# K of each graph turned through symmetric scores instead of by TensorE, one slot later, with new orders on the engines

### What does this kernel compute?

```python
z_l, z_g, v = x @ W_lang.T, x @ W_grav.T, x @ W_V.T
zn = z_l / max(norm(z_l), EPS)
A_l = max(zn @ zn.T, 0) * not_eye                  # symmetric
A_g = exp(-max(sq + sq.T - 2 * z_g @ z_g.T, 0) / (2 * sigma**2)) * not_eye   # symmetric
K_l = (A_l * adj) / max(rowsum(A_l * adj), EPS)    # rows scaled
K_g = (A_g * adj) / max(rowsum(A_g * adj), EPS)
K = w_l * K_l + (1 - w_l) * K_g
x = layernorm(x + (K @ v) @ W_O.T)
x = layernorm(x + W1.T @ x + bias)                 # W1 = adj * adj, inside each graph
```

### Which lines change?

The scores and the Gaussian are symmetric, so the turned K is the same matrix with the coefficients along the columns and the turned mask. The coefficients of graph g are turned by VectorE, written to DRAM and read back spread over the partitions; VectorE then builds the turned K from them, and ScalarE and VectorE split it straight from SBUF. TensorE's turn of K goes away in the loop (not in the drain). On VectorE, `k_mix`, `k_full` and the masking of the norms (one pass each) and `l_edges_by_row` give way to `links`, `l_degree`, `scale_g`, `scale_l`, `k_sum`, `k_masked` and `turn_coef`. Orders change: TensorE does K v of m-2 after the scores, the first projection and the W1 product of m-3, where it came first; VectorE adds x and takes the low part of the values later in its slot. The unused split of W1 in the set-up goes away, and a turned adjacency is loaded and masked.

```diff
+        coef_turned = sb("coef_turned", [P, 2, 32])
+        coef_rows = sb("coef_rows", [P, 2, P])
...
@@ sync
+                if 1 <= m < END:
+                    sp.wait_ge(coef_turn, m)
+                    sp.dma_start(coef_dram[(m - 1) % 2]..., coef_turned[0:P:32, :, :]).then_inc(coef_out, 16)
                 if m < END:
                     sp.wait_ge(block_turned, m + 1)
                     sp.dma_start(norm_dram[m % 2], norm_turned[0:P:32, m % 2, :]).then_inc(norm_out, 16)
...
+                if 1 <= m < END:
+                    sp.wait_ge(coef_out, 16 * m)
+                    if m >= 2:
+                        sp.wait_ge(k_set, m - 1)
+                    sp.dma_start(coef_rows[:, :, :], coef_dram[(m - 1) % 2]....partition_broadcast(P)).then_inc(coef_in, 16)
                 if m < END:
                     sp.wait_ge(norm_out, 16 * (m + 1))
-                    if m >= 2:
-                        sp.wait_ge(edges_l, m - 1)
+                    if m >= 1:
+                        sp.wait_ge(link_set, m)
@@ tensor
             for m in range(END):
-                if m >= 2:
-                    mix_values(m - 2)
                 score(m)
                 project_ahead(m, 0)
                 if m >= 3:
                     aggregate(m - 3)
+                if m >= 2:
+                    mix_values(m - 2)
                 project_ahead(m, 1)
                 turn_scores(m)
-                if m >= 1:
-                    turn_k(m - 1)
                 if m + 1 < END:
                     pe.wait_ge(v_lo, m + 1)
                     values(m + 1).then_inc(v_mm, 1)
@@ scalar
             for m in range(END):
                 p_copy(m)
                 if m >= 2:
-                    centred_high(m - 2)
-                v_high(m)
-                if m >= 2:
-                    square_1(m - 2)
-                hu_high(m, 0)
+                    kt_high(m - 2)
                 lower(m)
                 if m >= 4:
                     y_out(m - 4)
-                hu_high(m, 1)
-                if m >= 1:
-                    kt_high(m - 1)
-                distance_exp(m)
+                hu_high(m, 0)
+                v_high(m)
                 if m >= 3:
                     square_2(m - 3)
+                if m >= 2:
+                    centred_high(m - 2)
+                hu_high(m, 1)
+                if m >= 2:
+                    square_1(m - 2)
+                distance_exp(m)
@@ vector
+            def links(g):
+                p = g % 2
+                dve.wait_ge(norm_in, 16 * (g + 1))
+                dve.wait_ge(turned, g + 1)
...
+                dve.scalar_tensor_tensor(edges[:, p, 0, :], s_bank(g)[:, 0:P], 0.0, norm_cols[:, :],
+                                         ALU.max, ALU.mult).then_inc(link_set, 1)
+
+            def l_degree(g):
...
+                dve.scalar_tensor_tensor(edges[:, p, 1, :], edges[:, p, 0, :], 0.0, mask[:, :],
+                                         ALU.max, ALU.mult, accum_out=degree[:, p, 0:1]).then_inc(edges_l, 1)
+
+            def turn_coef(g):
...
+                dve.transpose(coef_turned[:, :, :].rearrange("p k n -> p (k n)"),
+                              coef[:, g % 2, :].unsqueeze(2).broadcast_to([P, 2, 32])).then_inc(coef_turn, 1)
+
+            def scale_g(g):
+                dve.wait_ge(coef_in, 16 * (g + 1))
...
+                dve.scalar_tensor_tensor(kmix[:, :], gauss_tile(g)[:, :], 1.0, coef_rows[:, 1, :],
+                                         ALU.min, ALU.mult).then_inc(g_scaled, 1)
+
+            def scale_l(g):
...
+                dve.scalar_tensor_tensor(edges[:, p, 0, :], edges[:, p, 0, :], inv_norm[:, p:p + 1], coef_rows[:, 0, :],
+                                         ALU.mult, ALU.mult).then_inc(l_scaled, 1)
+
+            def k_sum(g):
...
+                dve.tensor_tensor(kmix[:, :], kmix[:, :], edges[:, g % 2, 0, :], ALU.add).then_inc(mix_l, 1)
+
+            def k_masked(g):
...
+                dve.tensor_tensor(kmat[:, :], kmix[:, :], mask_t[:, :], ALU.mult).then_inc(k_set, 1)
...
             for m in range(END):
                 if m >= 2:
-                    add_x(m - 2)
+                    scale_g(m - 2)
                 if m >= 1:
-                    l_edges_by_row(m - 1)
+                    links(m - 1)
+                if m >= 2:
+                    scale_l(m - 2)
+                if m >= 1:
+                    l_degree(m - 1)
+                if m >= 2:
+                    k_sum(m - 2)
                 if m >= 3:
                     w1s_low(m - 3)
+                if m >= 2:
+                    k_masked(m - 2)
+                if m >= 1:
+                    invert(m - 1)
                 diagonals(m)
                 if m >= 1:
-                    invert(m - 1)
+                    turn_coef(m - 1)
+                if m >= 2:
+                    kt_low(m - 2)
+                split_ht(m + C)
+
+                if m >= 3:
+                    add_bias(m - 3)
+                turn_norm(m)
+                if m >= 2:
+                    add_x(m - 2)
                 v_low(m)
-                if m >= 1:
-                    k_mix(m - 1)
-                    k_full(m - 1)
-                turn_norm(m)
-                split_ht(m + C)
+                hu_low(m, 0)
                 if m >= 2:
                     centred_low(m - 2)
-                if m >= 3:
-                    add_bias(m - 3)
-                hu_low(m, 0)
-                if m >= 1:
-                    kt_low(m - 1)
                 hu_low(m, 1)
                 g_edges(m)
```

More of the change, by code:

```diff
@@ L44, with build @@
 WARM_UP = 6
-def build(nc, xt_d, x_d, adj_d, wlang_d, wgrav_d, wv_d, wot_d, gate_d, sigma_d, bias_d, out_d):
+def build(nc, xt_d, x_d, adj_d, adjt_d, wlang_d, wgrav_d, wv_d, wot_d, gate_d, sigma_d, bias_d, out_d):
     B, N, D = x_d.shape
@@ L82, in build @@
         kt = sb("kt", [P, 2, 2, P], F32R)
-        w1 = sb("w1", [P, 2, P], F32R)
         w1s = sb("w1s", [P, 2, P], F32R)
@@ L99, in build @@
         norm_turned = sb("norm_turned", [P, 2, 32])
-        norm_cols = sb("norm_cols", [P, 2, P])
+        norm_cols = sb("norm_cols", [P, P])
+        coef_turned = sb("coef_turned", [P, 2, 32])
+        coef_rows = sb("coef_rows", [P, 2, P])
         half_sq = sb("half_sq", [P, 2])
@@ L123, in build @@
         mask = sb("mask", [P, P])
+        mask_t = sb("mask_t", [P, P])
         w1f = sb("w1f", [P, 2, P])
@@ L138, in build @@
         w_in = [sem(f"w_in{k}") for k in range(3)]
-        adj_in, small_in = sem("adj_in"), sem("small_in")
+        adj_in, adjt_in, small_in = sem("adj_in"), sem("adjt_in"), sem("small_in")
         xt_in = [sem(f"xt_in{c}") for c in range(C)]
@@ L150, in build @@
         gate_exp, gate_ops = sem("gate_exp"), sem("gate_ops")
-        w1_sum, w1_hi, w1_lo = sem("w1_sum"), sem("w1_hi"), sem("w1_lo")
+        w1_sum = sem("w1_sum")
         ht_hi, ht_lo = sem("ht_hi"), sem("ht_lo")
@@ L163, in build @@
         end_var1, end_var2, end_rstd2 = (sem(f"end_{what}") for what in ("var1", "var2", "rstd2"))
+        coef_turn, coef_out, coef_in = sem("coef_turn"), sem("coef_out"), sem("coef_in")
+        link_set, l_scaled, g_scaled = sem("link_set"), sem("l_scaled"), sem("g_scaled")
         over_norm, gauss_exp = sem("over_norm"), sem("gauss_exp")
@@ L172, in build @@
         var_set, rstd_set, shift_set, y_set = sem("var_set"), sem("rstd_set"), sem("shift_set"), sem("y_set")
+        coef_dram = nc.dram_tensor("coef_scratch", [2, 2, P], F32, kind="Internal").ap()
         norm_dram = nc.dram_tensor("norm_scratch", [2, C, 32], F32, kind="Internal").ap()
@@ L257, in s_bank, with gauss_tile @@
             return {END: setup_ps, END + 1: hu_ps[0], END + 2: hu_ps[1], END + 3: s_ps[0]}.get(g, s_ps[g % 2])
+        def gauss_tile(g):
+            return adj if g < END and g % 2 else gauss
         def p_tile(g):
@@ L295, in _ @@
             sp.dma_start(adj[:, :], adj_d).then_inc(adj_in, 16)
+            sp.dma_start(mask_t[:, :], adjt_d).then_inc(adjt_in, 16)
             sp.dma_start(gate, gate_d.partition_broadcast(P)).then_inc(small_in, 16)
@@ L326, in _ @@
             for m in range(B + 4):
+                if 1 <= m < END:
+                    sp.wait_ge(coef_turn, m)
+                    sp.dma_start(coef_dram[(m - 1) % 2].rearrange("k (c n) -> c k n", c=C),
+                                 coef_turned[0:P:32, :, :]).then_inc(coef_out, 16)
                 if m < END:
@@ L331, in _ @@
                     load_chunk(m + 2 * C)
+                if 1 <= m < END:
+                    sp.wait_ge(coef_out, 16 * m)
+                    if m >= 2:
+                        sp.wait_ge(k_set, m - 1)
+                    sp.dma_start(coef_rows[:, :, :], coef_dram[(m - 1) % 2].rearrange("k n -> (k n)").partition_broadcast(P)).then_inc(coef_in, 16)
                 if m < END:
                     sp.wait_ge(norm_out, 16 * (m + 1))
-                    if m >= 2:
-                        sp.wait_ge(edges_l, m - 1)
```

(137 more changed lines are left out.)

1 line of the change is left out of this document (removed).

### What does the profiler show before the change?

How to read it: one execution, slowest core, us unless ns; L and a number is a source line. 1 busy time by engine, 2 the same in 40 slices (tenths; PEclk the granted TensorE clock), 3 DMA queues, 4 the chain that set the end, 5 groups by cost and what they waited for, 6 DMA issues and landing times.

```text
span 1178.7 us, 21731 instructions
## 1 busy us (share of the span) xinstructions
PE 1167.7 (99%) x6062; PEld 993.4 (84%) x6062; DVE 899.5 (76%) x3112; ACT 850.0 (72%) x1954; POOL 504.5 (43%) x1559
## 2 busy tenths in 40 slices
PE   9999999999999999999999999999999999999997
PEld 8888888888888888888888888888888888888885
DVE  5477777777777777787777777777777787777786
ACT  5467777777777777777777777776776776776767
POOL 0334444444444444444444444434434444434446
PEclk9999999999999999999999999999999999999999
DMA  5213223223223223223223223223223223223222
GB/s 191 82 58 111 88 90 115 88 94 111 88 93 111 89 92 113 88 92 113 89 90 114 88 90 110 93 89 114 89 89 116 89 88 116 88 88 114 81 80 71
DMA packets 77000, 114.79 MB, mean 97 GB/s; under 512 B 9552, under 2 KB 25552, under 8 KB 76880
## 3 DMA queue, kind: packets, MB, share of 16 engines
q1 hardware_dynamic: 76880, 113.41, 29.1%
HBM read 79.76 MB, written 33.62 MB: 96 GB/s over the span
## 4 chain that ended last, share of the span: by engine, by line
PE 97%; DMA 1%; SPq 1%; DVE 0%; POOL 0%; issue 0%; ACT 0%; POOLq 0%
PE v_ps L402 29%; PE hu_ps L388 20%; PE s_ps L442 15%; PE hu_ps L392 12%; PE kv_ps L431 7%; PE l_ps L458 7%; PE s_ps L422 2%; PE s_ps L477 1%; DMA xt<-xt_dram 1%; PE s_ps L402 0%; PE hu_ps L442 0%; PE s_ps L376 0%; SPq L297 0%; POOL rstd L1178 0%; PE setup_ps L388 0%
## 5 line engine op out<-in xcount | busy, mean ns | idle before, releaser
L402 PE MATMUL v_ps<-vo_w,ht 128*128 128x512 f32 x1512 | 376.8, 398 | 0.0
L402 PEld LDWEIGHTS v_ps<-vo_w,ht 128*128 128x128 f32 x1512 | 274.6, 188 | 52.2
L388 PE MATMUL hu_ps<-ht,u_hi 128*128 128x512 f32 x1016 | 274.4, 392 | 0.0
L388 PEld LDWEIGHTS hu_ps<-ht,u_hi 128*128 128x128 f32 x1016 | 182.9, 189 | 31.4
L442 PEld LDWEIGHTS s_ps<-hu,ht 128*128 128x128 f32 x1500 | 196.3, 191 | 9.7
L442 PE MATMUL s_ps<-hu,ht 128*128 128x256 f32 x1500 | 199.5, 283 | 0.0
L392 PE MATMUL hu_ps<-ht,u_lo 128*128 128x512 f32 x635 | 186.4, 391 | 0.0
L933 DVE SCALAR_TENSOR_TENSOR work<-kv_ps,xn 128x512 f32<-128x512 f32 x124 | 85.8, 692 | 128.9 <-PE kv_ps L431 128.9
L776 DVE TENSOR_TENSOR hu<-hu_ps,hu 128x512 fp32r<-128x512 f32 x254 | 173.1, 682 | 3.1 <-ACT hu L602 3.1
L626 ACT ACTIVATE hu<-hu_ps 128x512 fp32r<-128x512 f32 x248 | 147.8, 596 | 3.2 <-PE hu_ps L392 3.1
L685 ACT ACTIVATE w1s<-w1f,rstd 128x128 fp32r<-128x128 f32 x125 | 50.3, 402 | 131.3 <-POOL rstd L1118 131.2
(11 more groups left out here) (233 smaller groups left out, 1984.6 us busy)
## 6 DMA issues: line engine op xcount, KB each, us to landing
xt<-xt_dram SPq DMA_DIRECT2D x128, 256.0 KB, 3.7
xn<-x_dram SPq DMA_DIRECT2D x128, 256.0 KB, 3.9
out_dram<-rows SPq DMA_DIRECT2D x128, 256.0 KB, 3.2
norm_cols<-norm_scratch SPq DMA_DIRECT2D x124, 64.0 KB, 2.9
norm_scratch<-norm_turned SPq DMA_DIRECT2D x124, 0.5 KB
xt<-w_lang_dram SPq DMA_DIRECT2D x4, 256.0 KB, 3.5
work<-w_grav_dram SPq DMA_DIRECT2D x1, 1024.0 KB, 7.9
xn<-w_v_dram SPq DMA_DIRECT2D x1, 1024.0 KB, 10.2
```

The source lines that it names most:

```text
L388: pe.matmul(ps[:, :], u_hi[:, kind, d, c, :], ht[:, 0, (m // C) % 2, d, :, :], start=(d == 0), stop=False)
L402: mm = pe.matmul(v_bank(m)[:, :], ht[:, a, (m // GROUP) % 2, c, m % GROUP, :], vo_w[:, b, c, :], start=(c == 0 and (a, b) == VALUE_PASSES[0]),
```

### What were the times without the change?

| What | Value |
|---|---|
| Median of 3 runs | 1180.47 us |
| Profiled execution, its own time | 1180.6 us |
| Its span | 1178.7 us |
| TensorE (PE) busy | 1167.7 us, 99% |
| VectorE (DVE) busy | 899.5 us, 76% |
| ScalarE (ACT) busy | 850.0 us, 72% |
| GpSimd (POOL) busy | 504.5 us, 43% |
| Granted TensorE clock | 0.999 |
| Chain that ended last | PE 97%; of it L422 (scores turned) 2%, L477 (K turned) 1% |
| One slot, K v to K v in the timeline | 601.41 to 610.27 us |

### What was predicted before the run?

TensorE, busy 99% of the span, was taken to set the time: 1180.5 less 13 for the turn of K, plus about 2.5 for occasional waits and the drain, gives 1170 us, 8 times in 10 between 1165 and 1190.

### Did it help?

The kernel now needs 1.2% more time.

The changed kernel takes 1194.47 us (median of 4 runs, 1192.93 to 1196.06) against 1180.42 us before (median of 4 runs): a ratio of 1.0119, 95% interval 1.0101 to 1.0138. It is 14 us slower. The profiled execution took 1192.9 us with a span of 1191.1 us, and the granted TensorE clock was 0.999, as before.

What follows compares the result with a forecast made beforehand.

Steps and rivals of the forecast that it cites:

- The turn costs 0.10 us, 13 us in all.: TensorE's turn of K: 0.10 us between weight loads in a slot, 13 us saved over about 124 slots.
- VectorE stays near 85%, so only an order can hurt.: VectorE, 76% busy in a slot of 8.86 us, gets about 0.7 us more, staying under TensorE's time.
- The values' bank, with a slack of 0.1 to 0.2 us.: Low part ends 2.2 us after K v, TensorE's other work takes some 2.4; every fourth slot may overrun.
- the strongest way to the slower side: Low part of the values comes 0.4 us late, TensorE waits 0.25 us a slot: 1198 us; slower at all, 0.26.
- The norms' round trip: 4.7 us and 3.5 us of passes, together 8.2 us against 8.75: it fits.: Norms' turning to arrival through DRAM, 4.7 us, plus VectorE's passes to the next turning, 3.5 us, fit the 8.75 us slot.
- the term of about 2.5 us for occasional waits and the drain: Added to the forecast sum: about 2.5 us lost to occasional waits and the drain.
- It fits, unless the added coefficient transfers delay it by half a microsecond.: Condition on the norms' round trip: it fits the slot unless the coefficient transfers delay it by half a microsecond.

### Why was the prediction wrong?

**What set the result.** Taking the turn of K off TensorE is worth 12.9 us: with nothing but that left out, the kernel before took 1166.9 us, against 1179.9 us timed beside it. The changed kernel took 1194.5 us, so the change gives back 27.5 us, most of it through one wait. The norms make a round trip through DRAM in each slot, and VectorE turns the next norms only after it has used the last ones and done the passes that stand between, among them the small passes of K that the change added. The time from the turning of norms to their use is called their trip here. With the same passes and the same transfers, but the scores divided by norms that had landed a slot earlier, so that nobody waits for the newest, the kernel took 1172.9 us. So 21.6 us of the 27.5 hang on the wait for the norms, and all else that the change brought, passes, orders and late coefficients, costs the other 6.0. TensorE feels it as a late K v: idle 35.5 us ahead of its weight loads, where it was 14.5 us before and 18.1 us without that wait.

**"The turn costs 0.10 us, 13 us in all."** Right: 12.9 us measured. In the changed kernel the median slot took 8.76 instead of 8.85 us.

**"VectorE stays near 85%, so only an order can hurt."** Right: 82%, and it was an order that hurt. The passes by themselves cost little: the run that kept them all, but waited for no new norms, took 6.0 us more than the kernel before with only the turn left out, and TensorE stood idle for 4.3 us of it ahead of K v's loads, in slots with late coefficients. The rest, 1.7 us, was not traced.

**"The values' bank, with a slack of 0.1 to 0.2 us."** The slack was sized well: in a slot of the changed kernel without a late arrival the low part of the values ran from 631.79 to 632.47 us and the values' weights were loaded at 632.65. But this was named as the strongest way to the slower side, at 1198 us, and it is not what happened: TensorE waited for the low part of the values 3 times, for 2.1 us in all. That 1198 lies near the measured 1194.5 is luck. Where TensorE waited, it waited for K, in one late slot at 612.02 us for 0.71 us.

**"The norms' round trip: 4.7 us and 3.5 us of passes, together 8.2 us against 8.75: it fits."** This is the step that failed, and with it the term of about 2.5 us for occasional waits and the drain, which came out at 27.5 us. Both sizes were near: the median trip was 4.7 us in the kernel before, and 5.1 us in the changed one, and the passes measured 3.60 us. What failed was to hold a median against a limit. The 2.9 us to landing is the median of 124 transfers whose range was 2.8 to 4.4 us in the kernel before. A loop that returns in each slot pays for every trip above its room and gets next to nothing back for those below. Before, the room was 6.0 us, because as little as 2.85 us of passes lay between the norms' use and the next turning, and a trip of 6.17 us passed almost unseen. The change made it 3.60 us, by new small passes ahead of the reading of the diagonals, from which GpSimd makes the next norms, and by moving the split of `ht` and the adding of the bias (1.20 us) ahead of the turning, where 0.60 us had stood. That cut the room to 5.16 us. Added up slot by slot from starts and landings, the trips of the kernel before exceed 5.16 us by about 9 us in all, in 26 slots, and those of the changed kernel by about 23 us, in 54 slots: near the 21.6 us that the wait for the norms costs.

**"It fits, unless the added coefficient transfers delay it by half a microsecond."** The condition was named and priced at nothing. With the coefficients' transfers done once only, and all else kept, the kernel took 1180.6 us: 14 us of the loss are what these transfers do to the norms' trip and to their own, and the other part, up to the 1166.9 us of the kernel with only the turn left out, is there without them. What the transfers change is the landing: the norms' read took 3.5 us or more 12 times in the kernel before, 27 times in the changed one, and 5 times with the coefficients' transfers done once only. What they hardly change is the issue: the read normally goes out 1.8 us after the turning, and it went out more than 0.2 us later than that 12 times before, 21 times after (once at 2.6 us, 613.08 to 615.65), and still 19 times without those transfers. The trips' excess over 5.16 us fell from about 23 to about 13 us with them gone. So an estimate from these sums is that 10 of the 14 us came through the norms and 4 through the coefficients' own late arrivals; they were not tried apart.

The Trainium skill, page "DMA: Bandwidth & Descriptors", section "Rules for kernel authors", advises to issue a DMA early and to wait on its semaphore late. The traces agree: in the kernel before VectorE came to the norms 5.3 us after their turning (597.58 to 602.91) and waited for them 12 times; in the changed one it comes to them after 4.2 us (622.44 to 626.60) and waits 111 times.

**Was it only the norms?** An order that put the passes on K first cut VectorE's wait for the norms from 89.9 to 10.0 us, and the kernel took 1206.6 us. There VectorE waited for ScalarE's copy of the scores (42.0 us in all), for the coefficients (41.3 us, 54 times) and for GpSimd (38.5 us, in each slot), and a slot took 8.83 us even where the coefficients came in time. So that run is no measure of the norms' share, and an order that has enough room for both trips was not found here.

### What carries over to other kernels?

Where a result makes a round trip in each pass of a loop (through DRAM, or through another engine) and the next trip starts behind the work on the last one, add up the loop: trip plus the work behind it, against the pass. Compare the slack with the spread of the trip, not with its median, since the late ones are paid for nearly in full. A change that frees 0.1 us on the busiest engine and adds 0.75 us to the work in such a loop, by new passes and by a new order, is judged by the loop, however idle the engine that runs them.

### What did the runs show of the hardware that was not expected?

Small transfers spread widely, and here more traffic on the queue went with more late ones: the 64 KB read landed after 2.8 to 4.4 us in the kernel before, with 12 of 124 at 3.5 us or more; the changed kernel, with a 128 KB read in each slot, had 27, and the same kernel with that read done once had 5. The median rose from 2.9 to 3.2 us in the run that read both sets and waited for no new norms. The Trainium skill, page "DMA: Bandwidth & Descriptors", section "Anatomy of one DMA — SWDGE (gpsimd) path", has a fit of 2.0 us plus the bytes over 436 GB/s, of a DMA's fixed and variable part; an estimate from it is 2.15 us for 64 KB. That is another issuing engine than here, and the trace's shortest, 2.8 us, decides.

One and the same GpSimd instruction took different times beside different VectorE passes. From the timelines of the kernel before and of the changed kernel, the power that gives the inverse norms. Before, VectorE's pass beside it is the low part of the values, which reads `v_ps` from PSUM and began at 605.24 us; after, it is the one of the first line:

```profile
605.40 0.57 POOL L1089 TENSOR_TENSOR inv_norm<-sq_floor,powers 128x1 f32<-128x1 f32 x1
```

```profile
602.11 0.68 DVE L812 SCALAR_TENSOR_TENSOR ht<-ht,xt 128x512 fp32r<-128x512 f32 x1
...
602.35 0.87 POOL L1186 TENSOR_TENSOR inv_norm<-sq_floor,powers 128x1 f32<-128x1 f32 x1
```

Beside a pass that reads one operand from PSUM it took 0.57 us, beside one with both operands in SBUF 0.87 us, and where it began together with the latter, in the run with the passes on K put first, 1.10 us (600.89, VectorE's pass at 600.88). The Trainium skill, page "SBUF — State Buffer", section "SBUF: two separate sides", states that a VectorE instruction with two SBUF inputs that starts first holds a port pair for its whole length, and that a GpSimd instruction that reads SBUF has to wait for it. These three durations agree: the instruction was 0.30 us longer when it began 0.24 us into the pass, and 0.53 us longer when it began 0.01 us into it. The GpSimd pass between the degrees and their reciprocals became longer too, a mean of 0.56 us (0.58 us at 610.41) against 0.32 us in the kernel before. It lies inside the loop of the norms, but in the late slot of the kernel before it took 0.59 us as well (507.18), so it has no part in the 0.75 us.
